# First attention by chunks of keys with heads in pairs; thresholds of narrow rows searched from the lowest values

**Profiler page.** How to read it: one execution, slowest core, us unless ns; L and a number is a source line. 1 busy time by engine, 2 the same in 40 slices (tenths; PEclk the granted TensorE clock), 3 DMA queues, 4 the chain that set the end, 5 groups by cost and what they waited for, 6 DMA issues and landing times. The chain is left out here.

```text
span 5062.8 us, 64333 instructions
## 1 busy us (share of the span) xinstructions
PE 3742.5 (74%) x19294; PEld 2127.2 (42%) x19294; DVE 2701.4 (53%) x9842; ACT 2091.1 (41%) x5898; POOL 1379.8 (27%) x3919
## 2 busy tenths in 40 slices
PE   5877588776886768877688677877778776777767
PEld 1336433454334533345433454334543355433553
DVE  2167732676326763367633675237752378523784
ACT  0256412564126641266312663227622276123761
POOL 1034500354013530135301352014520145201451
PEclk6987769777697776977769777797777877788776
DMA  2011210212002120021200221002210021100111
GB/s 82 1 31 25 50 36 0 34 26 54 28 0 37 28 51 27 0 39 29 47 27 0 41 31 44 27 3 41 31 42 27 8 37 30 42 27 15 31 29 44
DMA packets 99762, 151.88 MB, mean 30 GB/s; under 512 B 19518, under 2 KB 86998, under 8 KB 96126
## 3 DMA queue, kind: packets, MB, share of 16 engines
q1 hardware_dynamic: 99326, 146.87, 14.2%
HBM read 64.90 MB, written 9.59 MB: 15 GB/s over the span
## 5 line engine op out<-in xcount | busy, mean ns | idle before, releaser
L668 PE MATMUL pm<-mixin,pre_b 128*128 128x258 f32 (+15 forms) x1088 | 477.6, 562 | 346.4 <-ACT xs L792 163.6
L507 POOL TENSOR_TENSOR rstd<-var,powers 128x4 f32<-128x4 f32 x32 | 32.5, 1016 | 1989.5 <-DVE var L517 1989.5
L681 PE MATMUL pt<-wsc,attn 128*128 128x128 f32 x2560 | 446.2, 334 | 92.7 <-POOL wsc L576 90.6
L616 PE MATMUL pa<-kT,qT 64*128 64x132 f32 (+3 forms) x1024 | 327.3, 533 | 241.5 <-ACT dots L774 129.0
L1061 DVE TENSOR_REDUCE dots<-po 128x1 f32<-128x384 f32 (+3 forms) x374 | 238.0, 642 | 460.6 <-PE po L1047 456.5
L681 PEld LDWEIGHTS pt<-wsc,attn 128*128 128x128 f32 x2560 | 392.6, 237 | 176.1 <-POOL wsc L576 131.8
L1273 ACT ACTIVATE vx<-pa 128x512 f32<-128x512 f32 (+3 forms) x512 | 205.4, 436 | 546.2 <-PE pa L1156 544.1
L801 ACT ACTIVATE ex<-xs,thr 128x420 f32<-128x420 f32 (+12 forms) x624 | 347.6, 560 | 198.8 <-POOL thr L593 150.0
L668 PEld LDWEIGHTS pm<-mixin,pre_b 128*128 128x128 f32 x1088 | 219.9, 248 | 484.3 <-issue 331.2
L859 DVE MAX8 top<-xs 128x8 f32<-128x420 f32 (+15 forms) x384 | 163.3, 434 | 399.6 <-ACT xs L792 399.3
L1164 PE MATMUL pt<-vx,dots 128*32 128x512 f32 (+3 forms) x1024 | 339.7, 481 | 0.0
(11 more groups left out here) (261 smaller groups left out, 8154.1 us busy)
## 6 DMA issues: line engine op xcount, KB each, us to landing
dots<-moe_dram SPq DMA_DIRECT2D x8, 2176.0 KB, 9.1
kT<-parts_dram SPq DMA_DIRECT2D x216, 64.0 KB
dots<-ffn_dram SPq DMA_DIRECT2D x8, 1536.0 KB, 6.9
at<-ffn_dram SPq DMA_DIRECT2D x8, 1280.0 KB, 10.2
mixin<-dots SPq DMA_DIRECT2D x32, 258.0 KB
mixin<-dots SPq DMA_DIRECT2D x32, 242.0 KB
mixin<-dots SPq DMA_DIRECT2D x32, 226.0 KB
parts_dram<-at SPq DMA_DIRECT2D x18, 384.0 KB, 4.5
```

Of the source, the lines that this page charges most:

```text
L616: nc.tensor.matmul(bank_of(("qk", t, 2 * c + odd, z))[:, 0:jn], qT_v[at:at + HD1, c, P * t:P * t + P], kT_v[at:at + HD1, c, j0:j0 + jn], s ...
L668: ins = nc.tensor.matmul(bank[:, 0:jn], pre_b[:, :], mixin[:, m % MIX_SLOTS, j0:j0 + jn], start=True, stop=not last)
L681: ins = nc.tensor.matmul(bank[:, P * k:P * k + P], attn[:, m % A_SLOTS, P * k:P * k + P], wsc[:, m % A_SLOTS], start=True, stop=True)
```

**Starting point.**

- median of 3 runs: 5071.07 us (5070.81 to 5072.09)
- profiled execution, its own time: 5064.44 us
- profiled execution, its span: 5062.8 us
- busy: TensorE, VectorE, ScalarE, GpSimd: 74%, 53%, 41%, 27% of the span
- experts' stage of the third sequence, 1901 to 1932 us: granted clock by stretches of 10 us: 0.61, 0.50, 0.50, and 0.67 from 1930 to 1940
- same stage: a reduction of 512 columns on VectorE: 0.69 us, one every 1.3 to 2.0 us
- second attention, widths 68 and 100, 1107 to 1120 and 1120 to 1133 us: VectorE busy: 12.47 and 12.93 us of 13.00
- one step of 100 columns, first match to result, 1120.41 to 1126.09 us: 5.68 us

**Computes.**

```python
# first attention: 16 heads of 8, causal, S = 512
scores = einsum('bhsd,bhtd->bhst', rope(q), rope(k)) / sqrt(8)
attn = softmax(where(causal, scores, -inf))
out = einsum('bhst,bhtd->bhsd', attn, v) @ w_out.T
# second attention: 16 heads of 64, 4 memory keys ahead of the 512
dots = einsum('hg,bgij->bhij', W_pre_th, einsum(q, k) * 10)
dots = where(causal, dots, lowest)
vk = top_k(dots, 64)[..., -1:]            # the 64th largest of each row
attn = softmax(where(dots < vk, lowest, dots))
```

**Patch.** First attention: the loop over heads becomes a loop over chunks of keys. For one chunk of 128 keys the scores of an even and an odd head are issued together, from partitions 0 to 50 and 64 to 114 of the stacked operands, into a bank of one ring and a bank of another, and then their two masks. The values of a chunk are multiplied for eight heads together, four products into the four groups of 32 partitions in turn, first for the even heads and then for the odd. The exponentials of two chunks are held, eight heads wide, in two buffers. The row scores are issued in pairs too, into two banks, with one masking product per bank. Second attention: for widths under 128 the rows are negated and the threshold is taken from the lowest values: the (w - 63)th lowest is the 64th largest.

```diff
 STACK = MAX_ROW + 3
-E_SLOTS = 3
+CHUNKS = SETS * TT
...
         part_t = at2[:, 7 * S:8 * S]
-        E_N = S + 3 * P + 2 * P + P
-        E_OFF = [0, S, S + 3 * P, S + 5 * P]
-        exps = vx[:, 0:E_SLOTS * E_N].rearrange("p (z n) -> p z n", z=E_SLOTS)
+        exps = [vx[:, 0:HS * S].rearrange("p (h n) -> p h n", h=HS), qT[:, 0:HS * 3 * P].rearrange("p (h n) -> p h n", h=HS)]
         v_pad = dots[:, F1_N:F1_N + TT * PAIRS * V_COLS].rearrange("p (k a n) -> p k a n", k=TT, a=PAIRS)
...
         KEYS, KEYS_AGAIN = scores_keys(False), scores_keys(True)
-        FRONT_A = (["v"] + [("st", h, k) for h in range(H0) for k in range(TT)] + ["x1T"]
+        ST = [("st", HS * g + 2 * a, k) for g in range(SETS) for k in range(TT) for a in range(HS // 2)]
+        FRONT_M = [("st", h + 1, k) for _, h, k in ST]
+        FRONT_A = (["v"] + ST + ["x1T"]
                    + [("f1", k) for k in range(KC)] + [("h1", k) for k in range(KC)] + [("h2", k) for k in range(KC)] + ["x2T"]
...
                              for g in range(SETS))
-        S_BESIDE = 6
-
         def after_product(t, k):
-            n, i = (TT - 1) * (MC + 1), (MC + 1) * t + k
-            return S_FIRST[len(S_FIRST) * i // n:len(S_FIRST) * (i + 1) // n]
+            n, i, pairs = (TT - 1) * (MC + 1), (MC + 1) * t + k, S_FIRST[::2]
+            return pairs[len(pairs) * i // n:len(pairs) * (i + 1) // n]
...
-        RINGS = [Ring(FRONT_A + KEYS[0]), Ring(FRONT_O + KEYS[1] + ["bad"]), Ring(KEYS[2]), Ring(KEYS[3])]
+        RINGS = [Ring(FRONT_A + KEYS[0]), Ring(FRONT_O + KEYS[1] + ["bad"]), Ring(FRONT_M + KEYS[2]), Ring(KEYS[3])]
         RINGS_AGAIN = [Ring(k) for k in KEYS_AGAIN]
...
+            def from_below(s):
+
+                wn = width(SEQ[PAIR * s])
+                place = wn - TOPK
+                done = [None] * PAIR
+                for z, m, n in pair_of(s):
+                    done[z] = chain.mark(nc.vector.tensor_scalar(left[z][:, 0:wn], xs[m % X_SLOTS][:, 0:wn], -1.0, None, ALU.mult))
+                for k in range(place // 8 + 1):
+                    for z in range(PAIR):
+                        if k:
+                            chain.after(done[z])
+                            done[z] = chain.mark(nc.vector.match_replace(out=left[z][:, 0:wn], in_to_replace=best[:, z, 0:8],
+                                                                         in_values=left[z][:, 0:wn], imm_value=LOWEST))
+                    for z in range(PAIR):
+                        chain.after(done[z])
+                        done[z] = chain.mark(nc.vector.max(out=best[:, z, 0:8], in_=left[z][:, 0:wn]))
+                chain.after(done[-1])
+                chain.link(nc.vector.tensor_scalar(bound[:, :], best[:, :, place % 8], -1.0, None, ALU.mult))
+                return [bound[:, z:z + 1] for z in range(PAIR)]
+
             def near_threshold(s):
...
                 else:
-                    bounds = in_turn(s) if width(SEQ[PAIR * s]) >= TOPK else [LOWEST] * PAIR
+                    w = width(SEQ[PAIR * s])
+                    bounds = [LOWEST] * PAIR if w < TOPK else from_below(s) if w < 2 * TOPK else in_turn(s)
                 for z, m, n in pair_of(s):
...
-            bank, w = o_bank(("s", i, h)), P * (i + 1)
-            for n in range(abreast(i)):
-                a, odd = divmod(h + 2 * n, 2)
-                nc.tensor.matmul(bank[:, w * n:w * n + w], q_stack[RB * odd:RB * odd + MAX_ROW, a, P * i:P * i + P],
-                                 k_stack[RB * odd:RB * odd + MAX_ROW, a, 0:w], start=True, stop=False)
-                ins = nc.tensor.matmul(bank[:, w * n + P * i:w * n + w], identb, mask_s, start=False, stop=True)
-            ins.then_inc(o_full, 1)
+            w, n = P * (i + 1), abreast(i)
+            banks = [o_bank(("s", i, h + odd)) for odd in range(2)]
+            for z in range(n):
+                for odd in range(2):
+                    at, a = RB * odd, h // 2 + z
+                    nc.tensor.matmul(banks[odd][:, w * z:w * z + w], q_stack[at:at + MAX_ROW, a, P * i:P * i + P],
+                                     k_stack[at:at + MAX_ROW, a, 0:w], start=z == 0, stop=False)
+            for odd in range(2):
+                diagonal = banks[odd][:, 0:n * w].rearrange("p (n w) -> p n w", n=n)[:, :, P * i:w]
+                nc.tensor.matmul(diagonal, identb, mask_s.unsqueeze(1).to_broadcast([P, n, P]), start=False,
+                                 stop=True).then_inc(o_full, 1)
...
                 pe.wait_ge(stack_in, 16 * 4 * SLOTS)
-                for i, h in S_FIRST:
+                for i, h in S_FIRST[::2]:
                     rows_scores(o_bank, i, h)
...
                 ins.then_inc(a_full, 1)
-                def columns_scores(h):
-
-                    at = RB * (h % 2)
-                    for k in range(TT):
-                        bank = a_bank(("st", h, k))
-                        nc.tensor.matmul(bank[:, 0:S - P * k], k_stack[at:at + STACK, h // 2, P * k:P * k + P],
+                def m_bank(key):
+                    if M.nth(key) > 2:
+                        pe.wait_ge(m_free, M.nth(key) - 2)
+                    return banks_m[M.bank(key)]
+
+                def columns_scores(h, k):
+
+                    banks = (a_bank(("st", h, k)), m_bank(("st", h + 1, k)))
+                    for odd in range(2):
+                        at = RB * odd
+                        nc.tensor.matmul(banks[odd][:, 0:S - P * k], k_stack[at:at + STACK, h // 2, P * k:P * k + P],
                                          q_stack[at:at + STACK, h // 2, P * k:S], start=True, stop=False)
-                        nc.tensor.matmul(bank[:, 0:P], identb, mask_t, start=False, stop=True).then_inc(a_full, 1)
-
-                def values0(h):
-
-                    pe.wait_ge(a_free, A.nth(("st", h, TT - 1)))
-                    a, odd = divmod(h, 2)
-                    at = 2 * SUM_COLS * (a % (HS // 2))
-                    for k in range(TT):
-                        ins = nc.tensor.matmul(banks_t[h // HS][at:at + 2 * SUM_COLS, P * k:S],
-                                               v_pad[:, k, a, SUM_COLS * odd:SUM_COLS * odd + 2 * SUM_COLS],
-                                               exps[:, h % E_SLOTS, E_OFF[k]:E_OFF[k] + S - P * k],
-                                               start=not odd and k == 0, stop=odd == 1 and k == TT - 1)
+                    for odd, full_sem in ((0, a_full), (1, m_full)):
+                        nc.tensor.matmul(banks[odd][:, 0:P], identb, mask_t, start=False, stop=True).then_inc(full_sem, 1)
+
+                def values0(n):
+
+                    g, k = divmod(n, TT)
+                    last = ST[HS // 2 * (n + 1) - 1][1]
+                    pe.wait_ge(a_free, A.nth(("st", last, k)))
+                    pe.wait_ge(m_free, M.nth(("st", last + 1, k)))
+                    for odd in range(2):
+                        for a in range(HS // 2):
+                            at = 2 * SUM_COLS * a
+                            ins = nc.tensor.matmul(banks_t[g][at:at + 2 * SUM_COLS, P * k:S],
+                                                   v_pad[:, k, HS // 2 * g + a, SUM_COLS * odd:SUM_COLS * odd + 2 * SUM_COLS],
+                                                   exps[n % 2][:, 2 * a + odd, 0:S - P * k], start=not odd and k == 0,
+                                                   stop=odd == 1 and k == TT - 1)
                     ins.then_inc(av0_done, 1)
...
                 pe.wait_ge(init_done, 1)
-                for h in range(H0 + 1):
-                    if h < H0:
-                        if h == HS:
-                            pe.wait_ge(rows_in, 32)
-                        columns_scores(h)
-                    for i, h2 in S_SECOND[S_BESIDE * h:S_BESIDE * (h + 1)]:
-                        rows_scores(o_bank, i, h2)
-                    if S_BESIDE * h < len(S_SECOND) <= S_BESIDE * (h + 1):
-                        maxima(pe, O, o_bank, 1)
-                    if h:
-                        values0(h - 1)
-                    if h == HS + 1:
+                second = S_SECOND[::2]
+                for n in range(CHUNKS + 1):
+                    if n == TT:
+                        pe.wait_ge(rows_in, 32)
+                    for b in range(HS // 2 * n, HS // 2 * (n + 1)):
+                        if n < CHUNKS:
+                            columns_scores(*ST[b][1:])
+                        if b < len(second):
+                            rows_scores(o_bank, *second[b])
+                            if b == len(second) - 1:
+                                maxima(pe, O, o_bank, 1)
+                    if n:
+                        values0(n - 1)
+                    if n == TT + 1:
                         sums_beside(0)
...
                 ins.then_inc(a_free, 1)
-                for h in range(H0):
-                    if h >= E_SLOTS:
-                        act.wait_ge(av0_done, h - E_SLOTS + 1)
-                    for k in range(TT):
```

(15 more changed lines are left out.)

**Predicted.** TensorE was taken to bound the first attention. Gains of 21 us there, 6 in the experts' stage and 7 in the search sum to 34 us, times 8 is 272 us: 4800 us, range 4710 to 4900.

**After the run.** The kernel now needs 7.6% less time.

The changed kernel takes 4686.09 us (median of 4 runs, 4677.0 to 4700.76), the kernel before 5070.94 us beside it (4 runs, 5070.7 to 5072.09): a ratio of 0.9245, 95% interval 0.9224 to 0.9266. The profiled execution has a span of 4675.4 us, 387.4 us less than before.

The account below looks back on a forecast made before the run.

Parts of the forecast that it names:

- The first attention: First attention, bound by TensorE: value products and paired scores gain, bank hand-over costs; net 21 us shorter per sequence.
- Transposed scores: First attention: one score beside another, two masks behind, save about 0.35 us per two heads and chunk; 11 us per sequence.
- Value products: First attention: column groups overlap by a factor of two, 2.27 to 1.15 us a head; 18 us per sequence.
- Row scores and hand-over of banks: First four chunks: pairs take both banks, VectorE's reductions no longer overlap the next pair, maxima return late; 8 us charged.
- Order by chunks: First attention, loop over chunks of keys instead of heads: the sum has no term for it.
- The experts' stage: Row scores hold TensorE at half clock for 31 us; VectorE's reductions become the bound at about 25: 6 us gained.
- The search: Second attention: 4.8 to about 0.8 us for 68 columns, 5.7 to 4.2 for 100; 11 us, 7 counted.
- The way to the other side: Slower case, 0.03: neither column groups nor row halves overlap, 10 us per sequence lost beyond the search's gain, 5150 us.

**Why the prediction was wrong.**

The measured ratio is 0.9245, 385 us gained; 272 us were forecast (34 us for each of eight sequences), with a range that begins at 4710 us, above the measured 4686 us. The direction was right, and so were the stages that gain. By the profile the sum was 15 us per sequence short: the first attention gave 19.7 us more than forecast and the experts' stage 3.8 us more; the search gave 3.4 us less, and 4.6 us were lost where no loss was forecast.

The main cause of the gain is that TensorE now runs several small matmuls at once. With all three kinds of overlap undone (value products, transposed scores, row scores), and the rest of the change kept, the kernel takes 5013 us, 326 us more than changed (ratio 0.9889 against 0.9245). The other 56 us are the order by chunks of keys, with what the search leaves on balance. These 326 us hold more than the overlap, and no run here separates it: TensorE also changes less often between matmuls of 51 and of 128 rows, since two scores now stand ahead of two masks, and the row scores have one mask per bank instead of one per head.

The first attention was forecast 21 us shorter and got 40.7 us shorter. Undone one upon the other, the runs give each term: value products of a chunk kept apart 12.0 us (55.7 to 67.8), with the transposed scores one after the other too 11.8 us more, with the row scores one bank at a time too 7.4 us more, and the remaining 9.5 us belong to the order by chunks. The sizes depend on what is undone already: alone, the transposed scores cost 7.8 us and the row scores 2.1 us. Against the terms of the sum:

- Transposed scores: 11 us forecast, 11.8 measured on top of the value products, 7.8 alone. The term was about right.
- Value products: 18 us forecast from a factor of two, 12.0 measured. The factor was wrong, but the term came out too large, not too small. Four column groups (groups of 32 output partitions) run at once: four passes start within 21 ns, where the passes of a single group start one after the other. The second attention, where two column groups alternate, had shown that both run at once: 29 ns a pass against 57. The prediction took the number of groups there as the limit. The product pieces of eight heads fell from 18.2 to 6.8 us. Part of this was taken back by the clock: TensorE ran at 2.4 GHz through all of the second half before (1.00) and at a mean of 0.75 after; in the piece at 1285.0 us the passes of 512 columns follow 853 ns apart. With the products apart it was granted 1.00 again.
- Row scores and hand-over of banks: a charge of 8 us forecast, a gain of 2.1 us (alone) to 7.4 us (on top of the others) measured. This is the step that failed. The prediction counted what taking two banks at once costs and did not count that pairing shortens the row scores on TensorE as it does the transposed ones. The waits that it named are there, but pairing spares TensorE more: in one sequence after, TensorE waits 5.6 us for VectorE's reductions, against 1.6 us before, and 1.2 us for the maxima coming back from memory (engine, line, what for: us in all, times, longest):

```profile
PE po L1066 <- DVE dots L1084: 4.3, 9, 1.0
PE pa L1182 <- ACT vx L1312: 1.5, 3, 0.7
PE po L1078 <- DVE dots L1084: 1.3, 1, 1.3
PE pa L1182 <- DMA kT<-maxes_dram: 1.2, 1, 1.2
```

- Order by chunks: put at nothing in the sum, 9.5 us measured. This is the second step that failed. Before, TensorE waited 4.7 us for ScalarE in this stage; with the three overlaps undone and the order by chunks kept no such wait is left. The other 4.8 us stay open.

The Trainium skill, TensorEngine Tiling (Array Packing), Theoretical Speedup, gives up to four times for a dimension of 32 or less. This case's trace agrees that four run at once, and shows what is kept of it: 2.7 times on the product pieces, with the lower clock. The same page of the Trainium skill says under PSUM Bottleneck that tiling does not speed up the emptying of the banks. The trace agrees in the experts' stage: VectorE's reduction of 512 columns takes 0.69 us before and after.

The experts' stage was forecast 6 us shorter, with VectorE's reductions as the new bound at 25 us; it got 9.8 us shorter, 33.2 to 23.4 us. TensorE does wait for the reductions now, as forecast, but VectorE waits as well: a pair of reductions comes every 2.03 us, takes 1.29 us and is preceded by 0.74 us of waiting for the next pair of scores. The two engines take turns:

```profile
1786.38 1.29 DVE L1084 TENSOR_REDUCE dots<-po 128x1 f32<-128x512 f32 x2 [0.74 <-PE po L1070]
1788.41 1.29 DVE L1084 TENSOR_REDUCE dots<-po 128x1 f32<-128x512 f32 x2 [0.74 <-PE po L1070]
```

The prediction did not count on the granted clock rising with that, from 0.54 to 0.91. With row scores one bank at a time alone the stage takes 33.0 us at 0.55 and the kernel 80 us more.

The search was forecast at 7 us of the 11 us that VectorE is spared. It gave 3.6 us. The steps shrank as forecast: one of 68 columns takes 0.8 us where 4.8 us stood, and one of 100 columns 4.1 us where 5.7 us stood. But the next one begins when ScalarE has brought the next rows, with VectorE idle up to 4.1 us. And these 3.6 us are lost again in a stretch that nobody changed, 4.55 us longer from the last residual to the gate product. There VectorE stops between two instructions that wait for nothing the profile shows, for 2.5 to 4.6 us and 3.7 us in the mean; the rest of the 4.55 us was not taken apart. With the old search alone put back the stop is gone and the kernel takes 4671 us, no more than changed. With the new search and VectorE's program filled up to its old length by memsets the stop is gone too, and the kernel takes 4651 us, ratio 0.9177. The number of instructions ahead of that place sets the stop. That it is a wait for instructions to be loaded was not shown.

The way to the other side, column groups and row halves (two heads on partitions 0 to 50 and 64 to 114) running in turn, did not occur: both start together, within 21 ns and 6 ns.

**What to carry to other kernels.**

Where a trace shows two column groups running at once, do not take two for the limit: here four of them did. Credit the overlap to every matmul that is paired, and not only its cost; then read the stage again, for the granted clock need not stay that of before. Undo the parts of such a change one upon the other as well as one at a time: singly they gave 12.0, 7.8 and 2.1 us in the first attention here, together 31.2. When a change makes an engine's program shorter, look for new pauses marked "issue" in stretches that it did not touch, and try whether filling removes them.

**What the runs showed of the hardware.**

The order of the value products within the queue did not matter: the even and the odd head of one column group issued one after the other still gave four passes within 40 ns, and the same time (ratio 0.9258 against 0.9245).

A stage that is worked off in fewer, overlapping matmuls was granted a lower clock in one place and a higher in another: 1.00 to 0.75 in the second half of the first attention, 0.54 to 0.91 in the experts' stage, where TensorE was busy 31.7 of 32 us before and 13.7 of 20 us after.

A stop of 2.5 to 4.6 us on VectorE came and went with 100 instructions in the loop and 100 in a branch not taken. It fell into the time in which a transfer of 2.2 MB was under way. The Trainium skill, Runtime: NRT & Kernel Launch, Instruction fetch mechanics, says that instructions are refilled in blocks by DMA and that a jump can force such a fetch. The traces agree in part: the stop moves with the length of the program, and in each of the eight stops a packet of 8 KB on a queue that the profile marks "instruction" ends 0.9 to 1.5 us before VectorE goes on. But such packets run at this place in the traces without a stop too, and the profile does not say for which engine they are, so a fetch as the cause is not shown.
